# Two b's instead of one, and half a down step instead of a quarter, between the units of a spread

### Which function is being tuned?

```python
q = q.reshape(b, n, 2, H, KD).transpose(2, 0, 1, 3, 4)
sim = jnp.einsum('pbnhd,hkpd->pbnhk', q, keys)
sx, ix = jax.lax.top_k(sim[0], TOPK)
sy, iy = jax.lax.top_k(sim[1], TOPK)
...
wd = down_embed[indices]
wu = up_embed[indices]
h = jnp.einsum('bnd,bnhkd->bnhk', x, wd)
h = gelu_new(h)
h = jax.nn.softmax(scores, axis=-1) * h
out = jnp.einsum('bnhk,bnhkd->bnd', h, wu)
```

### What does the change do?

Between the four units of the first spread TensorE now does two b's of the up stage instead of one, so eight b's in all instead of four, and the stretch behind the spread does b's 8 to 15 instead of 4 to 15. Between the units of the second spread it does six matmuls of a down step instead of three: steps 0 and 1 instead of step 0 alone, and the stretch behind begins with step 2. The first spread of block 0, the second spreads of blocks 0 and 8 are as before. No instruction is added or removed, and no other engine's program changes.

```diff
                 for u in range(4):
                     spread(i, 0, u)
                     if i:
-                        up(i - 1, other, 1, u, u + 1)
+                        up(i - 1, other, 1, 2 * u, 2 * u + 2)
                     if u == 1:
                         turn_picks(i, 1, 4 * i + (6 if more else 4))
                 if i:
-                    up(i - 1, other, 1, 4, 16)
+                    up(i - 1, other, 1, 8, 16)
                 else:
                     down(1, feat_parts[1], PRE, MID)
...
                     if not more:
                         up(i, par, 0, u, u + 1)
                     elif i:
-                        down_piece(i + 1, feat_parts[other], 0, 3 * u, 3 * u + 3)
+                        down_piece(i + 1, feat_parts[other], u // 2, u % 2 * 6, u % 2 * 6 + 6)
...
                     if i:
-                        down(i + 1, feat_parts[other], 1, GATE)
+                        down(i + 1, feat_parts[other], 2, GATE)
```

### What did one profiled run look like?

The page is one execution under the profiler, slowest core; times in us unless marked ns, Lnnn a source line. Parts: engine busy times, 40 slices in busy tenths (PEclk is TensorE's granted clock), DMA queues, the critical chain, the costliest instruction groups (busy, mean ns, idle before and its releaser), DMA issues.

```text
span 873.0 us, 23249 instructions
## 1 busy us (share of the span) xinstructions
PE 817.3 (94%) x9504; PEld 646.4 (74%) x9504; DVE 694.3 (80%) x2398; ACT 318.5 (36%) x549; POOL 434.7 (50%) x247
## 2 busy tenths in 40 slices
PE   7989999989999988838999999999999999999888
PEld 5747778747778856636887887877878878878767
DVE  1757672757674579999999998998999998999980
ACT  0243221243222144424064163452550742634530
POOL 0213221213222135766686677668566856776681
PEclk9999999999999999968999999999999999999989
DMA  9900006700001050000000000000000000000000
GB/s 344 424 34 0 19 37 270 309 4 0 18 36 56 1 206 13 3 2 15 25 3 15 26 14 9 21 14 26 3 15 26 9 8 27 13 15 3 14 15 13
DMA packets 14259, 45.86 MB, mean 53 GB/s; under 512 B 1872, under 2 KB 10704, under 8 KB 12624
## 3 DMA queue, kind: packets, MB, share of 16 engines
q1 hardware_dynamic: 13152, 44.05, 13.2%
q10 hardware_dynamic: 1008, 0.42, 0.2%
HBM read 33.19 MB, written 11.27 MB: 51 GB/s over the span
## 4 chain that ended last, share of the span: by engine, by line
PE 78%; DVE 11%; issue 8%; ACT 2%; POOL 1%; DVEq 0%; POOLq 0%; ACTq 0%
PE ps L963 20%; PE ps L844 19%; PE ps L792 11%; PE ps L810 7%; PE ps L950 7%; PE ps L921 6%; DVE arena L1328 2%; PE ps L771 2%; PE ps L873 2%; PE ps L755 1%; DVE top_i L1245 1%; PE ps L831 1%; PE ps L908 1%; DVE arena L1342 1%; PE ps L883 1%
## 5 line engine op out<-in xcount | busy, mean ns | idle before, releaser
L963 PE MATMUL ps<-arena 128*128 128x256 f16 x1728 | 200.4, 275 | 2.3 <-DVE arena L1351 1.5
L844 PE MATMUL ps<-arena 128*128 128x256 f16 x1728 | 199.7, 274 | 2.8 <-ACT arena L653 2.5
L963 PEld LDWEIGHTS ps<-arena 128*128 128x128 f16 x1728 | 166.8, 98 | 31.5 <-issue 11.4
L844 PEld LDWEIGHTS ps<-arena 128*128 128x128 f16 x1728 | 166.6, 98 | 30.9 <-issue 5.7
L543 POOL TENSOR_TENSOR arena<-arena 128x512 f16<-128x512 f32 x96 | 131.8, 1406 | 84.6 <-ACT arena L662 84.6
L528 POOL TENSOR_TENSOR exps<-row_exp,exps_in 128x56 f32<-128x56 f32 x18 | 166.9, 9274 | 1.4
L653 ACT ACTIVATE arena<-ps,act_scale 128x512 f32<-128x512 f32 x144 | 98.6, 686 | 87.0 <-PE ps L844 86.7
L792 PE MATMUL ps<-arena 128*128 128x384 f32 x336 | 111.4, 487 | 4.4 <-ACT arena L596 4.4
L471 POOL TENSOR_TENSOR rstd<-var_eps,neg_half 128x3 f32<-128x3 f32 x24 | 20.5, 852 | 185.0 <-DVE var_eps L1071 185.0
L662 ACT ACTIVATE arena<-arena 128x512 f16<-128x512 f32 x96 | 67.7, 776 | 83.0 <-DVE arena L1342 82.9
L792 PEld LDWEIGHTS ps<-arena 128*128 128x128 f32 x336 | 62.6, 190 | 47.1 <-ACT arena L596 6.8
(11 more groups left out here) (141 smaller groups left out, 972.4 us busy)
## 6 DMA issues: line engine op xcount, KB each, us to landing
arena<-in_patches SPq DMA_DIRECT2D x4, 1152.0 KB, 13.1
arena<-in_up SPq DMA_DIRECT2D x1, 4096.0 KB, 28.2
up_parts_dram<-arena SPq DMA_DIRECT2D x1, 4096.0 KB, 12.0
arena<-in_down SPq DMA_DIRECT2D x1, 4096.0 KB, 12.9
arena<-up_parts_dram SPq DMA_DIRECT2D x1, 4096.0 KB, 12.3
arena<-in_patches SPq DMA_DIRECT2D x6, 384.0 KB, 14.8
resid_dram<-arena SPq DMA_DIRECT2D x6, 384.0 KB, 2.3
feat_dram<-arena SPq DMA_DIRECT2D x6, 384.0 KB, 2.8
```

The lines of the kernel that those rows point to most:

```text
L844: ins = nc.tensor.matmul(ps[:, q % 2, b * GT:(b + 1) * GT], down_parts[:, 2 * q + b, w, c * EA:(c + 1) * EA], parts[:, x, c * GT:(c + 1) * ...
L963: ins = nc.tensor.matmul(ps[:, 7, r * DIM:(r + 1) * DIM], act_parts[:, par, b, r * P:(r + 1) * P, x], up_parts[:, b, w, :], start=(b == 0 ...
```

### How fast was the old version?

| | us |
|---|---|
| time, median of 3 runs | 876.25 (874.46 to 878.47) |
| time of the profiled execution | 874.89 |
| its span | 873.0 |
| TensorE matmul busy | 817.3 (94%) |
| TensorE weight load busy | 646.4 (74%) |
| VectorE busy | 694.3 (80%) |
| ScalarE busy | 318.5 (36%) |
| GpSimd busy | 434.7 (50%) |

### What happened to the run time?

The edit hardly moved the run time (-0.4%).

| | before | after |
|---|---|---|
| median | 875.26 us | 873.17 us |
| range | 874.46 to 878.47 | 871.65 to 873.96 |
| ratio | | 0.996 (95% interval 0.9947 to 0.9973) |
| span of the profiled execution | 873.0 | 872.2 |

By the ratio, with its interval, the change is faster by 0.4%. The ratio is not the quotient of the two medians, which differ by 2.1 us or 0.24% (the means by 2.8 us or 0.32%). The two traces differ by only 0.8 us: that of after is the slowest of its eight executions (873.96 us), that of before is 874.89 us, a little under its median.

A forecast was written before the change was run, and what follows sets the result against it. TensorE was taken to bound the kernel where the change acts. From 876.25 us, minus 4.0 us of gaps and plus 1.3 us at the end gave 873.5 us, range 870.8 to 878.0.

The forecast's parts named there:

- 5.0 us of gaps in the middle of spread units: TensorE at L950: 11 unexplained waits, 5.0 us in all, inferred as instructions arriving too slowly for small matmuls.
- 80% of them: Spread units on TensorE: some 80% of the gap time expected to go, minus 4.0 us.
- Two groups of three large matmuls: Between spread units: two b's or half a down step give 0.87 us of cheap issue instead of 0.43.
- VectorE's delay: After a spread's later last unit: VectorE's products end about 1.0 us later, hidden in the steady blocks.
- The step that failed: Gaps in spread units on TensorE, which bounds the kernel there: their removal counted as minus 4.0 us.
- the slack: Steady blocks: first half of one-hots ready 1.3 us before TensorE starts on it; about 0.2 us stays.
- The price at the end: Last changed block, chain on VectorE from 799.28: plus 1.1 us, and 0.2 us for the last first spread.
- the term of 4.0 us: Gaps inside spread units on TensorE: some 80% of 5.0 us expected to go, minus 4.0 us.
- The strongest way to the other side: Spreads: gaps stay, VectorE's slack is used up; 1.3 us tail, some 0.2 us in seven blocks, 879 us; no separate chance.

The follow-up runs named there:

- second measurement: The full change timed once more against the kernel before: 873.18 us against 875.96, ratio 0.996 (0.9946 to 0.9973).

### Why was the prediction right in its number and wrong in one step?

The prediction was 873.5 us (870.8 to 878.0), within 0.5% as the likeliest outcome; measured were 873.17 us and a ratio of 0.996 (0.9947 to 0.9973), which leaves it just open whether 0.5% was reached.

**Main cause: TensorE no longer waits for its own instructions inside the spreads, where they are shortest.** The prediction read 5.0 us of gaps in the middle of spread units, for which the profile names no releaser, as instructions arriving too slowly, and expected 80% of them to go: 4.0 us. In the trace after, 0.6 us of them is left, with 0.8 us in the down steps. The share varies: two more traces with the wider spacing in both spreads have 1.2 and 3.1 us left in the units, and the kernel before with only the transposes moved has 6.3 us instead of 5.0, so 80% holds for one trace of three. That the gaps are waits for instructions is shown: with 32 more instructions once at the head of TensorE's program in the expert blocks, the gaps stood 16 small matmuls earlier in the same unit in all four spreads that show one in both kernels (30 to 14, 47 to 31, 48 to 32, 43 to 27), and each gap ended 2.2 to 2.9 us after a packet of the instruction queue had begun. A semaphore from another engine would have kept them in place. The change moved them in the same way: nine more large matmuls ahead of a unit, and the gap in it came nine small matmuls earlier (58 to 49). The page of the profile has 71 packets and 1.16 MB on that queue, 16 KB each. The Trainium skill, "Runtime: NRT & Kernel Launch", section "Instruction fetch mechanics", says that the sequencer brings in its program in blocks of 16 KiB, 256 instructions, while it executes, and that crossing a block is mostly hidden. The size of the packets agrees; the hiding fails here, where 128 instructions are run through in 0.90 us: 5.0 us of 873 were waits for them.

**The size of the filler.** Two groups of three large matmuls were counted as 0.87 us; six in a row took 0.76 us. VectorE's delay was forecast at 1.0 us and was less in the steady blocks: it went on to the top keys 7.3 us after the first small matmul of a second spread, against 6.9 us in five of six blocks of the kernel before and 6.7 us in the sixth, so 0.4 to 0.6 us later.

**The step that failed: every gap taken away was counted as time won (minus 4.0 us), since TensorE bounds the blocks.** For the second spreads that was wrong. The prediction compared VectorE with one deadline only, the one-hots for the next spread, and called the steady blocks safe; there the slack held (0.94 us left). It missed a nearer one: TensorE transposes the next block's picks after eight down steps, and for that it needs the weights that VectorE writes behind its products and the top keys. In four of the six steady blocks of the kernel before, the weights were ready only 0.06 to 0.09 us before TensorE came to the transposes. In block 2 the weights are written until 510.27 us, and the transposes start at 510.33:

```profile
509.91 0.36 DVE L1302 SCALAR_TENSOR_TENSOR picks<-exps,inv_z 128x64 f32<-128x64 f32 x2
```
```profile
510.33 0.55 PE L936 MATMUL ps<-ident,picks 128*128 128x128 f32 x3
```

So most of the gap time in the second spreads was time that TensorE would have spent in waiting for the weights anyway. For blocks 1 to 6, counted from the first small matmul of the second spread (us):

```
                               before                                 after
VectorE starts L1240            9.11  9.04  8.82  9.08  9.10  9.09     9.47  9.46  9.46  9.46  9.46  9.47
weights are written            15.09 15.08 14.47 15.10 15.07 15.09    15.10 15.10 15.10 15.11 15.10 15.11
TensorE starts the transposes  15.18 15.13 14.90 15.16 15.38 15.16    15.15 15.15 15.16 15.17 15.15 15.17
```

In five of six blocks the weights are no later than before, although VectorE starts later. Its delay vanishes in one instruction between the top keys and the weights, L1240, which took 1.67 us in block 2 before, 1.27 us in block 2 after, and 0.69 us in block 3 before:

```profile
504.23 1.67 DVE L1240 TENSOR_TENSOR arena<-top_v 128x512 f32<-128x512 f32 x1
563.97 0.69 DVE L1240 TENSOR_TENSOR arena<-top_v 128x512 f32<-128x512 f32 x1
```
```profile
504.02 1.27 DVE L1240 TENSOR_TENSOR arena<-top_v 128x512 f32<-128x512 f32 x1
```

GpSimd runs its part of the product splits beside it, in block 2 before and in block 2 after:

```profile
502.84 2.52 POOL L543 TENSOR_TENSOR arena<-arena 128x512 f16<-128x512 f32 x2
```
```profile
502.20 2.54 POOL L543 TENSOR_TENSOR arena<-arena 128x512 f16<-128x512 f32 x2
```

These end at 505.36 and 504.74 us, and L1240 ends at 505.90 and 505.29 us, 0.54 and 0.55 us behind them. In blocks 1 to 7 of seven traces it ends so, 0.5 to 0.6 us behind an instruction of GpSimd. It looks as if L1240 waits until GpSimd's instruction is through; no run tested that. Among the six blocks above only block 3 of before was early enough (8.82 us) to get in behind the instruction of GpSimd before that one, and had its weights 0.6 us earlier; with the wider spacing none gets there (9.46 us).

Without its gaps TensorE now comes to the transposes up to 0.6 us before the weights, and waits: five times and 2.8 us in the trace between 400 and 810 us. In the two other blocks of the seven a gap of 0.4 us in the down steps took the wait's place. The six stretches from a second spread to the next first one stayed as they were, 179.7 us before and 179.9 us after. With only the second spread changed the same wait appeared and the kernel took 876.05 us against 876.10 (ratio 0.9995, 0.9979 to 1.0011). With the full change and the transposes one down step later the wait was gone, the six stretches fell from 179.9 to 177.5 us, and the kernel took 871.21 us (ratio 0.9946, 0.9926 to 0.9966). The same move on the kernel before did nothing (0.9998, 0.9979 to 1.0016).

**The price at the end.** In the last block that was changed, the chain passes to VectorE, and the delay is paid. Forecast were 1.1 us there and 0.2 us in the last first spread; the stretches grew by 0.91 us (28.00 to 28.91) and 0.31 us (19.79 to 20.10), 1.2 us in all against 1.3. The first comes from the second spread's half: with only the first spread changed it stayed at 28.00.

**The sum.** Forecast were 2.7 us less: 4.0 us of gaps against 1.3 us at the end. In the traces the first spreads gained 2.0 us (208.7 to 206.7), the second spreads lost 0.2 us (179.7 to 179.9), and the end lost 1.2 us, which is 1.0 us less in all. The times say 2.1 us by the medians, and 2.8 in a second measurement. A part of the difference is the choice of the traces, of which that of after is the slowest of eight executions, 0.8 us above its median, and that of before lies 0.4 us below its own. The length of single gaps changes from execution to execution (at one place of the same spread 0.62 us with the change, and 0.90 us with the change and the later transposes). So that the forecast hit the measured time so closely is in part luck: the term of 4.0 us paid only in the first spreads.

**The strongest way to the other side** was that fetching would lag whatever stands between the units. It did not in the main: the gaps in the spreads fell from 5.0 us to 0.6, 1.2 and 3.1 us in three traces.

**What stays open** is whether the second half of the change is worth anything by itself. The traces show its gain turned into a wait; the times (ratio 0.9977, 0.9959 to 0.9994, for the first half alone, and 0.996, 0.9947 to 0.9973, for both) allow for a small one. One possible reason, not tested: the wider spacing shortens the rare long gaps too, and these cost much; in one trace of the kernel before with only the transposes moved such a stretch took 31.14 us, with a gap of 1.65 us in it, while in four of the six it was 29.67 to 30.16.

### What carries over to other kernels?

Gaps inside a run of very short instructions, at no semaphore, and without a releaser, are worth checking against the instruction queue; longer instructions between them (here 0.76 instead of 0.43 us for each 0.90 us of short ones) cover most of the fetch, and only the order changes. A gap taken away is time won only up to the next point where the engine meets another one: look for every later wait, the nearest first, even where it shows as none, because the other engine's result comes just in time (here 0.06 us ahead). Spreading a producer's units out also delays everything that its consumer does next. When such a point is the limit, move it: one down step later was enough here.

### What was not expected of the hardware?

How slowly a block of instructions comes in. The instruction queue from 524 to 534 us in the kernel before (packets, MB, share of 16 engines):

```profile
q8 instruction: 2, 0.03, 1.5%
```

That is 1.5% of 16 times 10 us for two packets, 1.2 us each. A gap ends 2.2 to 2.9 us after the packet began (58 gaps, eight traces), so TensorE goes on only 1.2 to 1.6 us after its block of instructions has been carried over. In the kernel before, the gaps inside spread units began 1.5 to 2.4 us after the start of the packet, and in that time TensorE had passed one or two groups of large matmuls. The wider spacing makes each group 0.33 us longer (0.76 less 0.43), which would give 0.33 to 0.66 us more time for a packet. Of its ten gaps inside units between 400 and 812 us nine were 0.18 to 0.66 us long; at the place of the tenth, 1.10 us, 0.62 us was left. That is an estimate from these numbers of why the wider spacing was mostly enough.

A wait behind another engine can hide inside an instruction. VectorE's L1240, 0.69 us at its shortest, took up to 1.67 us beside GpSimd, with its end 0.5 to 0.6 us behind the end of one of GpSimd's instructions each time. If that is a wait for GpSimd, which no run tested, the views show it as a long instruction and not as a wait.
